# Adaptive mix and expert FFN: half of the tiles mixed in x's natural order and permuted through DRAM

## The diff under test

Quarters 0 and 1 stay as they are (`TURNED` = 16 tiles). For quarters 2 and 3 (`NATURAL` = 16 tiles) x is also passed untransposed (`xn`) and loaded by rows into `x_nat`, 2 MB per quarter. `natural` mixes a block of 128 features in their natural order straight from `x_nat`, with no transposition; VectorE adds the bias into `t_nat`, SyncE writes it to DRAM, and GpSimd gathers it back in permuted order into `t`, now a ring of 6. The natural block n is computed in step n + 4, between the two halves of a down product. The copies to `xp` from tile 3 on move from VectorE to ScalarE, between its two gelus. The aggregation for the later quarters moves ahead of mix(1) and up(0), and its bias row is copied after the matrices. The gather of the three later quarters (768 KB per chunk) is split: the second quarter after the first eight scatters, the last two quarters after the next eight.

```diff
+            load_x(NAT_Q)
+            for n in range(NATURAL):
+                q, m = n // CHUNKS, n % CHUNKS
+                sp.wait_ge(s_t_nat, n + 1)
+                sp.dma_start(t_dram[q][m * P:(m + 1) * P, :], t_nat[:, n % N_RING, :]).then_inc(s_t_out[m], 16)
+                if n == 0 and NAT_Q + 1 < QT:
+                    load_x(NAT_Q + 1)
...
+            def gather_t(r):
+                if not TURNED <= r < TILES:
+                    return
+                q, c = r // CHUNKS, r % CHUNKS
+                pool.wait_ge(s_upped, (r - T_RING + 1) * MC)
+                if c == 0:
+                    for m in range(CHUNKS):
+                        pool.wait_ge(s_t_out[m], 16 * (q - NAT_Q + 1))
+                pool.indirect_dma_start(out=t[:, r % T_RING, :], out_offset=None, in_=t_dram[q - NAT_Q],
+                                        in_offset=bass.IndirectOffsetOnAxis(ap=perm_sb[:, c:c + 1], axis=0),
+                                        ).then_inc(s_t_in[r % T_RING], 16)
...
             for r in range(TILES):
+                gather_t(r + 4)
                 scatter(r)
                 if r < CHUNKS:
-                    gather_rest(r)
+                    gather_second(r)
+                elif r < 2 * CHUNKS:
+                    gather_last(r - CHUNKS)
...
+            def take_xp(r):
+                if not 3 <= r < TURNED:
+                    return
+                act.wait_ge(s_trans, r + 1)
+                act.wait_ge(s_mix, r - 1)
+                nc.scalar.activation(xp[:, r % 2, :, :], ps[:, ZB:ZB + 2, 0:HALF], ACT.Copy).then_inc(s_xp, 1)
...
                     nc.scalar.activation(hid[:, r % 2, c, :, :], ps[:, HB + 2 * c:HB + 2 * c + 2, :],
                                          ACT.Gelu).then_inc(s_gelu, 1)
-                if r == 0:
-                    take_rest()
+                    if c == 0:
+                        take_xp(r + 2)
...
+            def natural(r, n):
+                q, m = NAT_Q + n // CHUNKS, n % CHUNKS
+                pe.wait_ge(s_t, min(r + 2, TURNED))
+                pe.wait_ge(s_xp, min(r + 3, TURNED))
+                if n:
+                    pe.wait_ge(s_t_nat, n)
+                if n == 0:
+                    pe.wait_ge(s_mixw, 3)
+                if m == 0:
+                    pe.wait_ge(s_x_nat[q], 32)
+                for a in range(PAIRS):
+                    pair = q * PAIRS + a
+                    for h in range(2):
+                        for j in range(2):
+                            last = nc.tensor.matmul(ps[half(j), ZB + h, HALF + a * CH:HALF + (a + 1) * CH],
+                                                    x_nat[half(h), q % 2, a, m * P + j * DH:m * P + (j + 1) * DH],
+                                                    mix_w[half(h), pair, :], start=True, stop=True)
+                last.then_inc(s_nat, 1)
...
                 for n in range(MC):
                     pe.wait_ge(s_gelu, r * MC + n + 1)
+                    if n:
+                        for m in natural_in(r + 1):
+                            natural(r + 1, m)
                     for e in range(HEADS):
...
             mix(0)
             trans(1)
+            aggregate_rest()
+            mix(1)
             up(0, 0)
-            mix(1)
+            trans(2)
             up(0, 1)
-            trans(2)
-            aggregate_rest()
             for r in range(1, TILES - 1):
                 mix(r + 1)
```

More of the change, by code:

```diff
@@ L15, with natural_in @@
 HW = TW // 2
+NAT_Q = 2
+TURNED = NAT_Q * CHUNKS
+NATURAL = TILES - TURNED
+T_RING, N_RING = 6, 4
+def natural_in(r):
+    return [r - 4] if 0 <= r - 4 < NATURAL else []
 BQ = B // QT
@@ L38, with adaln_ffn @@
 C_ALL = C_WK + OB * CH
-def adaln_ffn(nc, xt_first, xt_rest, perm, packed, up_l, down_l, out):
+def adaln_ffn(nc, xt_first, xt_second, xt_last, xn, perm, packed, up_l, down_l, out):
     f32, i32 = mybir.dt.float32, mybir.dt.int32
@@ L77, in adaln_ffn @@
         xp = sb("xp", [P, 2, 2, HALF])
-        t = sb("t", [P, 2, TW])
+        t = sb("t", [P, T_RING, TW])
+        x_nat = sb("x_nat", [P, 2, PAIRS, D])
+        t_nat = sb("t_nat", [P, N_RING, TW])
+        t_dram = [nc.dram_tensor(f"t_dram{q}", (D, TW), f32, kind="Internal").ap() for q in range(NAT_Q, QT)]
         hid = sb("hid", [P, 2, MC, HEADS, TW])
@@ L89, in adaln_ffn @@
         s_sel = sem("s_sel")
-        s_att_t, s_aggb, s_bias_row, s_bias_out = sem("s_att_t"), sem("s_aggb"), sem("s_bias_row"), sem("s_bias_out")
+        s_att_t, s_bias_row, s_bias_out = sem("s_att_t"), sem("s_bias_row"), sem("s_bias_out")
         s_aggw, s_mixw = sem("s_aggw"), sem("s_mixw")
@@ L94, in adaln_ffn @@
         s_gathered = [sem(f"s_gathered{c}") for c in range(CHUNKS)]
-        s_gathered_rest = [sem(f"s_gathered_rest{c}") for c in range(CHUNKS)]
+        s_gathered_second = [sem(f"s_gathered_second{c}") for c in range(CHUNKS)]
+        s_gathered_last = [sem(f"s_gathered_last{c}") for c in range(CHUNKS)]
+        s_x_nat = [sem(f"s_x_nat{q}") for q in range(QT)]
+        s_nat, s_t_nat = sem("s_nat"), sem("s_t_nat")
+        s_t_out = [sem(f"s_t_out{m}") for m in range(CHUNKS)]
+        s_t_in = [sem(f"s_t_in{k}") for k in range(T_RING)]
         s_scattered = sem("s_scattered")
@@ L143, in load_dn, with load_x @@
                 sp.dma_start(dn_sb[:, lo:hi, :], dn_rows[:, lo:hi, :]).then_inc(s_dn[n], 16)
+            def load_x(q):
+                rows = xn[q * TW:(q + 1) * TW, :].rearrange("(a p) d -> p a d", p=P)
+                for h in range(2):
+                    sp.dma_start(x_nat[:, q % 2, :, h * TW:(h + 1) * TW], rows[:, :, h * TW:(h + 1) * TW]
+                                 ).then_inc(s_x_nat[q], 16)
             load_up(0)
@@ L162, in _ @@
             load_dn(3)
+            load_x(NAT_Q)
[5 more added lines that the diff above has]
+                    load_x(NAT_Q + 1)
+                if n == CHUNKS - 1 and NAT_Q + 2 < QT:
+                    load_x(NAT_Q + 2)
             sp.wait_ge(s_scattered, TILES * 16)
@@ L173, in gather, with gather_second, gather_last @@
                                         ).then_inc(s_gathered[c], 16)
-            def gather_rest(c):
-                pool.indirect_dma_start(out=g[:, c, 1:QT, :].rearrange("p q n -> p (q n)"), out_offset=None,
-                                        in_=xt_rest,
+            def gather_second(c):
+                pool.indirect_dma_start(out=g[:, c, 1, :], out_offset=None, in_=xt_second,
                                         in_offset=bass.IndirectOffsetOnAxis(ap=perm_sb[:, c:c + 1], axis=0),
-                                        ).then_inc(s_gathered_rest[c], 16)
+                                        ).then_inc(s_gathered_second[c], 16)
+            def gather_last(c):
+                pool.indirect_dma_start(out=g[:, c, 2:QT, :].rearrange("p q n -> p (q n)"), out_offset=None, in_=xt_last,
+                                        in_offset=bass.IndirectOffsetOnAxis(ap=perm_sb[:, c:c + 1], axis=0),
+                                        ).then_inc(s_gathered_last[c], 16)
+            def gather_t(r):
[7 more added lines that the diff above has]
+                pool.indirect_dma_start(out=t[:, r % T_RING, :], out_offset=None, in_=t_dram[q - NAT_Q],
+                                        in_offset=bass.IndirectOffsetOnAxis(ap=perm_sb[:, c:c + 1], axis=0),
+                                        ).then_inc(s_t_in[r % T_RING], 16)
             def scatter(r):
@@ L223, in _ @@
             nc.scalar.activation(xp[:, 1, :, :], ps[:, HB + 2:HB + 4, 0:HALF], ACT.Copy).then_inc(s_xp, 1)
[L225 to L233, removed]
+            for bank in range(2):
+                act.wait_ge(s_aggw, 2 + bank)
+                nc.scalar.activation(
+                    mix_w[:, PAIRS:QT * PAIRS, bank * 32:(bank + 1) * 32].rearrange("p a (n o) -> p n a o", n=2),
+                    aggregated_rest(slice(0, P), bank), ACT.Copy).then_inc(s_mixw, 1)
+            nc.scalar.activation(mix_b_row[:, :], ps[0:B, YB, 2 * REST:2 * REST + CH], ACT.Copy).then_inc(s_bias_row, 1)
+            def take_xp(r):
[4 more added lines that the diff above has]
+                nc.scalar.activation(xp[:, r % 2, :, :], ps[:, ZB:ZB + 2, 0:HALF], ACT.Copy).then_inc(s_xp, 1)
             for r in range(TILES):
@@ L276, in select @@
                                         ALU.mult).then_inc(s_sel, 1)
[L278 to L285, removed]
             def take_t(r):
-                if not 0 <= r < TILES:
+                if not 0 <= r < TURNED:
                     return
@@ L294, in take_t @@
                 dve.wait_ge(s_mix, r + 1)
-                if r >= 2:
-                    dve.wait_ge(s_upped, (r - 1) * MC)
+                if r >= T_RING:
+                    dve.wait_ge(s_upped, (r - T_RING + 1) * MC)
                 mixed = ps[:, ZB:ZB + 2, HALF:2 * HALF].rearrange("p h (a o) -> p h a o", o=CH)
-                to = t[:, r % 2, :].rearrange("p (a h o) -> p h a o", h=2, o=CH)
```

(76 more changed lines are left out.)

## What the kernel has to compute

```python
att = softmax(gelu(gelu(embedding @ W0 + b0) @ W1 + b1) @ W2 + b2)
agg_w = einsum('bk,koi->boi', att, weight)
mixed = einsum('boi,bih->boh', agg_w, x) + (att @ bias_k)[:, :, None]
t = mixed.reshape(2048, 1024)[:, perm].reshape(2048, 16, 64)
t = gelu(einsum('bhd,hdm->bhm', t, up))
t = einsum('bhm,hmd->bhd', t, down).reshape(2048, 1024)
out = x + t[:, argsort(perm)].reshape(x.shape)
```

## The kernel as it stood

| | before |
|---|---|
| median of three runs (lowest to highest) | 162.5 us (161.47 to 162.59) |
| profiled execution | 161.38 us, span 159.3 us |
| TensorE matmul busy | 149.9 us (94%) |
| VectorE busy | 83.2 us (52%) |
| ScalarE busy | 70.6 us (44%) |
| GpSimd busy | 46.8 us (29%) |
| DMA | 20.51 MB, mean 129 GB/s |
| granted TensorE clock | 0.998 |

### Its profile

One profiled execution on the slowest core, in us unless ns is written; L12 is line 12 of the kernel. 1 busy time (PEld: TensorE's weight loads), 2 busy tenths in 40 slices (PEclk: granted clock), 3 DMA queues, 4 the chain that ended last, 5 costly groups with the idle time before them and its releaser, 6 DMA issues.

```text
span 159.3 us, 6881 instructions
## 1 busy us (share of the span) xinstructions
PE 149.9 (94%) x3159; PEld 90.8 (57%) x3159; DVE 83.2 (52%) x138; ACT 70.6 (44%) x79; POOL 46.8 (29%) x53
## 2 busy tenths in 40 slices
PE   7787999999999999999999999999999999999950
PEld 6654645566556666566666566665566665664320
DVE  1243165555566556665555566556655555664330
ACT  3855533444444443333444444433334444444500
POOL 3772004444443441122222222211222222222240
PEclk9999999999999999999999999999999999999999
DMA  4677449977777773211111101111111111011131
GB/s 114 162 238 251 136 126 318 359 263 263 266 228 244 256 232 113 72 66 70 70 70 66 56 33 51 70 70 66 70 70 70 66 70 64 35 43 70 66 132 66
DMA packets 7612, 20.51 MB, mean 129 GB/s; under 512 B 1184, under 2 KB 3616, under 8 KB 7584
## 3 DMA queue, kind: packets, MB, share of 16 engines
q0 software_dynamic: 4352, 16.78, 30.4%
q1 hardware_dynamic: 3088, 3.29, 6.8%
q10 hardware_dynamic: 144, 0.00, 0.1%
HBM read 11.67 MB, written 8.40 MB: 126 GB/s over the span
## 4 chain that ended last, share of the span: by engine, by line
PE 91%; ACT 2%; DVE 1%; issue 1%; POOLq 1%; POOL 1%; DVEq 0%
PE ps L462 36%; PE ps L483 33%; PE ps L438 9%; PE ps L416 8%; PE ps L340 2%; PE ps L492 1%; PE ps L381 1%; ACT L211 1%; POOLq L46 1%; ACT hid L240 1%; POOL out L189 1%; DVE g L318 0%; DVE t L299 0%; PE ps L364 0%; PE ps L394 0%
## 5 line engine op out<-in xcount | busy, mean ns | idle before, releaser
L240 ACT ACTIVATE hid<-ps 128x1024 f32<-128x1024 f32 x64 | 62.2, 1022 | 75.4 <-PE ps L462 75.4
L462 PE MATMUL ps<-t,up_w 64*64 64x512 f32 x512 | 63.4, 590 | 1.0 <-DVE t L299 0.7
L189 POOL DMA_INDIRECT out<-g,idx x32 | 30.9, 965 | 101.0 <-DVE g L312 98.6
L483 PE MATMUL ps<-hid,dn 64*64 64x512 f32 x480 | 58.7, 590 | 0.0
L312 DVE TENSOR_TENSOR g<-ps,g 128x512 f32<-128x512 f32 x60 | 41.2, 687 | 26.5 <-PE ps L483 26.5
L285 DVE COPY xp<-ps 128x512 f32<-128x512 f32 x30 | 20.8, 692 | 29.7 <-PE ps L416 29.7
L416 PEld LDWEIGHTS ps<-cond,g 64*64 64x64 f32 x1024 | 24.5, 134 | 13.9 <-issue 10.5
L438 PEld LDWEIGHTS ps<-mix_w,xp 64*64 64x64 f32 x1024 | 24.4, 134 | 13.7 <-issue 8.0
L462 PEld LDWEIGHTS ps<-t,up_w 64*64 64x64 f32 x512 | 22.1, 134 | 14.8 <-issue 14.8
L483 PEld LDWEIGHTS ps<-hid,dn 64*64 64x64 f32 x480 | 20.8, 134 | 13.8 <-issue 12.8
L299 DVE TENSOR_TENSOR t<-ps,mix_b 128x512 f32<-128x512 f32 x32 | 21.9, 683 | 5.4 <-PE ps L438 5.4
(11 more groups left out here) (42 smaller groups left out, 17.8 us busy)
## 6 DMA issues: line engine op xcount, KB each, us to landing
mix_b<-bias_dram SPq DMA_DIRECT2D x3, 256.0 KB, 3.9
up_w<-up_l SPq DMA_DIRECT2D x1, 512.0 KB
dn<-down_l SPq DMA_DIRECT2D x1, 512.0 KB, 6.6
out<-g,idx POOLq DMA_INDIRECT x32, 2.8
up_w<-up_l SPq DMA_DIRECT2D x2, 128.0 KB, 3.4
dn<-down_l SPq DMA_DIRECT2D x2, 128.0 KB, 5.0
up_w<-up_l SPq DMA_DIRECT2D x1, 256.0 KB, 2.8
dn<-down_l SPq DMA_DIRECT2D x1, 256.0 KB, 3.1
```

What stands on the lines that cost most here:

```text
L189: pool.indirect_dma_start(out=out, out_offset=bass.IndirectOffsetOnAxis(ap=idx[:, c, q:q + 1], axis=0), in_=g[:, c, q, :], in_offset=None) ...
L240: nc.scalar.activation(hid[:, r % 2, c, :, :], ps[:, HB + 2 * c:HB + 2 * c + 2, :], ACT.Gelu).then_inc(s_gelu, 1)
L462: last = nc.tensor.matmul(ps[half(j), HB + 2 * n + e, :], up_w[half(e), c, n * P + j * DH:n * P + (j + 1) * DH], t[half(e), r % 2, :], sta ...
L483: last = nc.tensor.matmul(ps[half(e), YB + i, :], dn[half(i), c, e, n, :], hid[half(i), r % 2, n, e, :], start=(n == 0), stop=(n == MC - 1))
```

## Measured

The kernel now needs 7.0% more time.

The change makes the kernel slower: 173.11 us, median of four runs (172.65 to 174.46), against 162.55 us for the kernel before (161.47 to 163.85). The ratio is 1.070, 95% interval 1.065 to 1.076. The profiled execution took 174.46 us, its span is 172.6 us (before: 161.38 and 159.3).

A forecast was written before the change was run, and what follows sets the result against it. TensorE was taken to bound the kernel, never idle in the steady state at 4.38 us a tile. Sum: 162.5 - 7.0 - 2.5 + 3 + 1 = 157.0 us, range 153.0 to 160.8.

The forecast's parts named there:

- The removed work: On TensorE: 16 of 32 tiles lose their transposition, the natural mix costs no more than the old: -7.0 us.
- The late rows: First natural product, near 31 us: x's natural rows, requested behind the last weights, land at 35 to 37 us; stall +3 us.
- The shared banks: Up to 15 tiles take turns in one PSUM bank pair, ScalarE's copy and VectorE's add between: +1 us.
- The start: Aggregation moved into the wait for t(0) lets up(1) start 2 to 3 us earlier: -2.5 us.
- The way to slower: Rows 6 us late and some 11 both-mix tiles stalling 0.6 us each: about 164 us; any slower outcome 0.06.
- The way through DRAM: Mixed tiles' transfers through DRAM are issued some three tiles ahead, on queues nearly idle after 60 us; no cost given.

## Review

### Why the prediction was wrong

The prediction was 157.0 us, faster; measured were 173.1 us, 10.6 us slower than before. The main cause is that the first natural block (the 32 products that mix 128 features of x's rows in their natural order) needs 2 MB of x that have not arrived: TensorE stood for 6.1 us there, and came out of it at the 1.2 GHz level. With every natural block two steps later and nothing else changed, the wait and the low clock were gone and the kernel took 166.9 us: 6.2 of the 10.6 us (about 1.3 of it because two steps fewer held both mixes). The second cause is the pair of PSUM banks that three blocks of a step now share (transposition, natural block and mix): 0.65 us in each step that holds both mixes. The third is smaller and not explained: 2.0 us at the end of the kernel, where SyncE's last wait is 4.2 us and not 2.2; 27 more semaphores in the kernel before, idle or used, did not lengthen it.

**The removed work, right.** Sixteen transpositions of 0.44 us, 7.0 us, were to leave TensorE. Steps without them take 3.5 to 4.03 us in place of 4.38, and the natural block costs 0.46 us wherever it does not wait. So the saving was there; it was spent elsewhere.

**The late rows, foreseen but sized at half.** The step was: the load is asked for late, behind the last weights, and costs 3 us of stall. Its own times, a landing at 35 to 37 us for a product at 31, make 4 to 6 us; the sum took 3. By the chain the rows landed at 41.6 us; they had been asked for at 24.2 us, 1.3 us later than the last weights had been issued in the kernel before. The estimate took 3.7 to 4.5 MB at 300 GB/s. By the trace the rate was no worse, 344 GB/s from 24 to 38 us, but there was more to move: 4.81 MB by then, and a last 0.35 MB that came in until 41.6 us, at a mean of 88 GB/s from 38 to 42 us with the 16 engines busy for less than a quarter of that time. TensorE stood from 35.6 to 41.7 us, so more than half of its 6.1 us was this tail. With the natural blocks two steps later the same load was in by about 39.2 us, so the end of the tail differs from kernel to kernel or from execution to execution; what sets it was not tried.

**The clock, left out.** The prediction priced a wait as a wait. After TensorE had stood from 35.6 to 41.7 us the granted clock was 0.50 (1.2 GHz) until 47 us, and up took 2.63 us in place of 1.72; the natural block, half of down, mix and up together lost some 2.4 us. The Trainium skill's page "TensorE: Matmul & The Clock Gate", section "HAM oscillation — how this bites in real kernels", says that a wait for a DMA between blocks of products can throttle the array again, so that the next block starts cold. This trace agrees, with the 0.50 behind the 6.1 us wait.

**The shared banks, foreseen but sized at a seventh.** The step was: ScalarE's copy and VectorE's add stand between blocks that use one pair of banks, +1 us in all. It was 0.65 us in each of ten full steps, about 6.5 us. The copies take 0.60 us (ScalarE) and 0.69 us (VectorE), and the work between the blocks is half a down product of 0.86 us; the handing over (0.07 to 0.19 us to the copy, 0.14 to 0.25 us back) eats the difference. TensorE hardly waits by the profile (0.03 to 0.18 us), yet each block behind such a gap takes 0.69 us on the chain and not 0.46, since its start no longer overlaps with the end of the products ahead. With the natural blocks two steps later, the transposition moved between the two halves of up, so that the copy of the transposed x (xp) has 1.7 us, and VectorE's copies cut to half, the step took 4.88 us instead of 5.47; the kernel's time, 166.1 us against 166.9, hardly shows it. That the kernel orders these accesses at all, though the blocks write other columns than those being copied, fits a rule of the Trainium skill's page "PSUM — Partial Sum Buffer", section "PSUM bank collisions raise a hardware error": two engines must not access one bank at once in the same quadrant of 32 partitions, even at other addresses. No run here shows that rule.

**The start, a gain that could not be kept.** The aggregation moved into a wait was to bring up(1), the up product of the second tile, 2 to 3 us forward, and the sum took 2.5 us for it. But the first natural block waited for a load whose chain of waits holds no work of TensorE, so time gained ahead of it would only have made the wait longer. The two terms could not be added. The gain is not to be seen in the measured profile either: up(1) starts at 18.07 us, against 17.69 before. There the last 18 warm-up products took 2.10 us, not 1.18, and the first transposition 1.13, not 0.69. The longer warm-up comes and goes without the change: the kernel before with 27 more semaphores, raised by earlier warm-up products, had 2.10 as well, and the changed kernel with later natural blocks and halved copies had 1.18. Between kernels that started alike some 0.9 to 1.9 us are gained: 16.06 us (later natural blocks, the transposition between the halves of up) against 16.92 (the kernel before with those semaphores), and 15.81 us (later natural blocks, halved copies) against 17.69. At 31 to 34 us the changed kernel then lost some 1.2 us in gaps inside up and the transposition that the profile puts to no releaser, while the DMA share was 1.03 to 1.04; their cause was not tried.

**The way to slower, with both its conditions met.** The prediction said that 6 us of lateness and 0.6 us for each of 11 tiles would give about 164 us; both came (6.1 us of stall, 0.65 us a step). Its own terms add up to 162.5 - 7.0 - 2.5 + 6 + 6.6 = 165.6 us. What it lacked up to the 173.1 us measured are the clock (2.4 us), the longer end (2.0 us), and a start that by TensorE's arrival at the first natural block showed 1.5 us of loss and not 2.5 us of gain. These sizes are of one execution, the slowest. The prediction held this way as unlikely, 0.06 for any slower outcome. Signs of both stood in the kernel before: 16 engines busy 85% of the time from 25 to 40 us without the 2 MB, and a copy of 0.69 us on VectorE that would have to fit beside half of a 1.75 us down product.

**The way through DRAM, right in this kernel, with little to spare.** Its queues were called nearly idle after 60 us, and its transfers three tiles ahead. The queues were not idle, with a DMA share of 0.47 to 0.90 from 60 to 120 us, yet the changed kernel shows no wait for t, the mixed tile gathered back in permuted order. But with the natural blocks two steps later TensorE waited 1.6 us for it, and 2.6 us once the steps were shorter: GpSimd's queue, filled there with three transfers of 1.3 us one behind the other, is what this wait goes back to on the chain.

### What to carry to other kernels

A load that a new stage needs is priced by all that is in flight beside it until its last piece lands, and by the clock that TensorE loses while it waits; what TensorE gains ahead of such a wait does not count. Work that is saved on the bound engine is kept only if the blocks that are left still have more work between them than the copy they wait for takes, with its handing over. Where a product is cut to let another in matters too: the down product, four quadrants at a time, cut at its half cost nothing by itself here, cut at its quarter 0.76 us a step.

### What the runs showed of the hardware

A block of 32 products of 64x64 that starts behind other products takes 0.46 us on the chain, and 0.69 us when it starts behind a gap, even one of 0.03 us. A load of 2 MB beside other transfers ended in a tail: 4.81 MB moved at 344 GB/s, the last 0.35 MB at 88 GB/s. A down product cut after its first quarter made a step 4.79 us long instead of 4.03. The granted clock of the page reads 1.00 from 5 to 13 us in every profile here, while equal products took 0.69 us in one execution and 1.13 us in another. The first natural block, at a granted 0.50, took 1.13 us too, so the slow start may have run at the lower level; no row shows that. And 27 more semaphores, used or not, changed neither the time (ratios 0.998 and 1.002) nor the end of the kernel.
